# Softmax of a batch in six pieces, attention gathered further ahead, 128-row small matmuls, later fcW products, four result buffers

### What does this kernel compute?

```python
def gat_conv(x, src, dst, W, att_src, att_dst, bias):      # 10000 nodes, 20000 edges with both directions and loops
    h = (x @ W).reshape(N, HEADS, HID)                     # 4 heads of 256
    a_src = jnp.sum(h * att_src, axis=-1)
    a_dst = jnp.sum(h * att_dst, axis=-1)
    e = jax.nn.leaky_relu(a_src[src] + a_dst[dst], 0.2)
    m = jax.ops.segment_max(e, dst, num_segments=N)
    e = jnp.exp(e - m[dst])
    s = jax.ops.segment_sum(e, dst, num_segments=N)
    alpha = e / (s[dst] + 1e-16)
    out = jax.ops.segment_sum(alpha[:, :, None] * h[src], dst, num_segments=N)
    return out.reshape(N, HEADS * HID) + bias
# the edges given (10000 random in both directions and 10000 loops, sorted by dst) get 10000 loops more
h = relu(gat_conv(layernorm(x), src, dst, W1, ...))        # x 10000 x 512, W1 512 x 1024
h = relu(gat_conv(h, src, dst, W2, ...))                   # W2 1024 x 1024
x = x + h @ fcW + fcb                                      # fcW 1024 x 512
# then, on layernorm(x): gate logits by gate_w (512 x 8), 8 Sinkhorn rounds over 10000 tokens,
# the top 1250 tokens of each expert, those with a gate over 0.5 multiplied by its 512 x 512 matrix,
# added up by token, divided by (count + 1), and added to x
```

### What does the change do?

The softmax of a batch is cut into six stages instead of four: the second and the third are halved, and from the seventh batch on the batch starts two steps earlier. GpSimd gathers attention rows up to 17 tiles ahead instead of 14. The matmuls that used 64, 32 or 1 rows use 128, with zeros in what was not there. The product of a piece of fcW with the gate matrix comes one step later. In layer 2 the results go round four buffers instead of two; the bias rows' tile, free by then, holds two of them.

```diff
-        one_rows = sbg("one_rows", [2 * C1, P], F32R)
-        one_zero = sbg("one_zero", [1, 2, HEADS], F32R)
+        one_rows = sbg("one_rows", [P, P], F32R)
+        one_zero = sbg("one_zero", [P, 2, HEADS], F32R)
...
+        out_stored = [sem(f"out_stored{n}") for n in range(4)]
...
+        def result_of(t):
+
+            return (result, bias_row)[t // 2 % 2][:, t % 2, :]
...
             if b < 3:
-                return ((-6, -5, -4, -3), (-4, -3, -2, -1), (-1, 0, 1, 1))[b][stage]
-            return BATCHES[b][0] - 6 + stage
+                return ((-6, -5, -5, -4, -4, -3), (-4, -3, -3, -2, -2, -1), (-1, 0, 0, 1, 1, 1))[b][stage]
+            if b < 6:
+                return BATCHES[b][0] - 6 + (0, 1, 1, 2, 2, 3)[stage]
+            return BATCHES[b][0] - 8 + stage
...
-                        sp.dma_start(out[t * P:t * P + rows, :], result[0:rows, t % 2, 0:D]).then_inc(stored[t % 2], 16)
-                        sp.dma_start(xn_rows[t * P:t * P + rows, :], result[0:rows, t % 2, D:2 * D]).then_inc(stored[t % 2], 16)
+                        sp.dma_start(out[t * P:t * P + rows, :], result_of(t)[0:rows, 0:D]).then_inc(out_stored[t % 4], 16)
+                        sp.dma_start(xn_rows[t * P:t * P + rows, :], result_of(t)[0:rows, D:2 * D]).then_inc(out_stored[t % 4], 16)
...
-                    upto = min(i + 14, 3 * i + 12) + 1
+                    upto = min(i + 14 + min(3, max(0, (i - 8) // 4)), 3 * i + 12) + 1
...
-                        if stage == 1:
+                        if stage == 2:
                             exponentials(b)
...
-                fold(t.n - FOLD_STEP)
+                fold(t.n - FOLD_STEP - 1)
+                if t.n == NT - 1:
+                    fold(KH)
...
-                    pe.matmul(shares, hot_q[0:C1, g % 2, 0, :], beta_t[0:C1, s, 1, j, :, :].rearrange("p v h -> p (v h)"), start=False, stop=False)
-                    pe.matmul(shares, one_rows[0:1, :], one_zero[:].rearrange("p v h -> p (v h)"), start=False, stop=True).then_inc(own_summed, 1)
+                    pe.matmul(shares, hot_q[:, g % 2, 0, :], beta_t[:, s, 1, j, :, :].rearrange("p v h -> p (v h)"), start=False, stop=False)
+                    pe.matmul(shares, one_rows[:], one_zero[:].rearrange("p v h -> p (v h)"), start=False, stop=True).then_inc(own_summed, 1)
...
-                        elif stage == 2:
+                        elif stage == 3:
                             turn_counts(b)
-                        elif stage == 3:
+                        elif stage == 5:
                             turn_shares(b)
...
                     dve.tensor_tensor_scan(chained(run_max, m), gap[0:rows, 0:WINDOW], e, -BIG, ALU.add, ALU.max)
                     dve.drain()
+
+                def shift_by_top(b):
...
                     dve.scalar_tensor_tensor(chained(seg_sum, m), chained(seg_sum, m), 1e-16, weight_own, ALU.add, ALU.add)
                     dve.drain()
+
+                def divide_shares(b):
...
                     dve.reciprocal(chained(seg_sum, m), chained(seg_sum, m))
...
-                        if t >= 2:
-                            dve.wait_ge(stored[t % 2], 16 * ((NT + 1 - t % 2) // 2) + 32 * (t // 2))
+                        if t >= 4:
+                            dve.wait_ge(out_stored[t % 4], 32 * (t // 4))
...
-                        (pack_terms, shift_terms, find_shares, keep_shares)[stage](b)
+                        (pack_terms, shift_terms, shift_by_top, find_shares, divide_shares, keep_shares)[stage](b)
```

More of the change, by code:

```diff
@@ L333, in gnn_ffn_kernel @@
         m_msg = result[:, 1, :]
[L335 to L338, removed]
+        fcb_in = gathered[:, 0:D + EXPERTS]
+        fcb_rows = sbg("fcb_rows", [P, D + EXPERTS], F32R)
+        row_int = sbg("row_int", [P, 1], I32)
+        row_mask = sbg("row_mask", [P, 1])
+        first_row = sbg("first_row", [P, 1])
         x_plus = sbg("x_plus", [P, 2, D])
@@ L530, in by_node @@
             return bank((1, (2 * t + 1) % 3)[n])[:, 512 - 2 * HEADS:512]
+        def result_of(t):
+            return (result, bias_row)[t // 2 % 2][:, t % 2, :]
         def folded(c):
-            return bank(3 * (c % 2))[:, FOLDED + c // 2 * EXPERTS:FOLDED + (c // 2 + 1) * EXPERTS]
+            return bank(3 * ((c + 1) % 2) if c < KH else 0)[:, FOLDED + c // 2 * EXPERTS:FOLDED + (c // 2 + 1) * EXPERTS]
         def sums_of(half):
@@ L556, in stage_of @@
             if b < 3:
-                return ((-6, -5, -4, -3), (-4, -3, -2, -1), (-1, 0, 1, 1))[b][stage]
-            return BATCHES[b][0] - 6 + stage
+                return ((-6, -5, -5, -4, -4, -3), (-4, -3, -3, -2, -2, -1), (-1, 0, 0, 1, 1, 1))[b][stage]
+            if b < 6:
+                return BATCHES[b][0] - 6 + (0, 1, 1, 2, 2, 3)[stage]
+            return BATCHES[b][0] - 8 + stage
         def batches_at(i):
-            return [(b, stage) for b in range(len(BATCHES)) for stage in range(4) if stage_of(b, stage) == i]
+            return [(b, stage) for b in range(len(BATCHES)) for stage in range(6) if stage_of(b, stage) == i]
         def chained(a, m):
@@ L724, in gat_layer @@
                 if n == 0:
-                    sp.dma_start(fcb_in[:, 0:D], fcb.rearrange("(o n) -> o n", o=1).to_broadcast((2 * C1, D))).then_inc(small_in, 16)
+                    sp.dma_start(fcb_in[:, 0:D], fcb.rearrange("(o n) -> o n", o=1).to_broadcast((P, D))).then_inc(small_in, 16)
                     for m in range(2):
@@ L740, in gat_layer @@
                             att_store(1, part)
-                for m in range(2):
-                    sp.wait_ge(stored[m], 16 * (1 + 2 * n) * ((NT + 1 - m) // 2))
+                if n == 0:
+                    for m in range(2):
+                        sp.wait_ge(stored[m], 16 * ((NT + 1 - m) // 2))
+                else:
+                    for m in range(4):
+                        sp.wait_ge(out_stored[m], 32 * ((NT + 3 - m) // 4))
                 if n == 1:
@@ L1055, in normalised @@
                     act.wait_ge(scale_ready, t + 1)
-                    act.activation(result[:, t % 2, D:2 * D], result[:, t % 2, 0:D], ACT.Identity, bias=ln_scale[:, t, 1:2], scale=ln_scale[:, t, 0:1]).then_inc(xn2_ready, 1)
+                    act.activation(result_of(t)[:, D:2 * D], result_of(t)[:, 0:D], ACT.Identity, bias=ln_scale[:, t, 1:2], scale=ln_scale[:, t, 0:1]).then_inc(xn2_ready, 1)
                 def overfull_tile(t, rows, count, before_it, nth):
@@ L1709, in _ @@
             dve.wait_ge(small_in, 16)
-            dve.tensor_copy(fcb_in[:, D:D + EXPERTS], folded(KH)[0:2 * C1, :])
+            dve.tensor_copy(fcb_in[:, D:D + EXPERTS], folded(KH))
             for k in range(KH):
@@ L1716, in _ @@
             dve.wait_ge(consts, 2)
-            dve.tensor_scalar(row_int[:], part_no[0:2 * C1, :], C1 - 1, None, ALU.bitwise_and)
+            dve.tensor_scalar(row_int[:], part_no[:], C1 - 1, None, ALU.bitwise_and)
+            dve.tensor_scalar(first_row[:], part_no[:], 0.0, None, ALU.is_equal)
             dve.drain()
-            dve.tensor_copy(one_rows[:], ones[0:2 * C1, :])
+            dve.tensor_copy(one_rows[:], ones[:])
             dve.tensor_scalar(row_mask[:], row_int[:], 0.0, None, ALU.is_equal)
             dve.drain()
-            dve.tensor_scalar(one_zero[:, 0, :], ones[0:1, 0:HEADS], 1.0, None, ALU.mult)
-            dve.tensor_scalar(one_zero[:, 1, :], ones[0:1, 0:HEADS], 0.0, None, ALU.mult)
+            dve.memset(row_mask[2 * C1:P, :], 0.0)
+            dve.tensor_scalar(one_zero[:, 0, :], ones[:, 0:HEADS], first_row[:, 0:1], None, ALU.mult)
+            dve.tensor_scalar(one_zero[:, 1, :], ones[:, 0:HEADS], 0.0, None, ALU.mult)
+            dve.tensor_scalar(beta_t[:].rearrange("p s c j v h -> p (s c j v h)"), iota[:, 0:1].to_broadcast((P, 4 * BATCH_MOST * 2 * HEADS)), 0.0, None, ALU.mult)
+            dve.drain()
             dve.tensor_scalar(fcb_rows[:], fcb_in, row_mask[:, 0:1], None, ALU.mult)
@@ L1777, in shift_terms @@
                     dve.drain()
+                def shift_by_top(b):
+                    m = BATCHES[b][1]
+                    rows = m * HEADS
+                    e, mine = bank(7)[0:rows, WINDOW:2 * WINDOW], bank(7)[0:rows, 2 * WINDOW:3 * WINDOW]
                     dve.tensor_tensor_scan(backwards(chained(seg_max, m)), backwards(gap[0:rows, 1:WINDOW + 1]), backwards(chained(run_max, m)), -BIG, ALU.add, ALU.max)
@@ L1800, in find_shares @@
                     dve.drain()
+                def divide_shares(b):
+                    m = BATCHES[b][1]
+                    rows = m * HEADS
+                    weight, weight_own = expo[0:rows, 0, :], expo[0:rows, 1, :]
                     dve.reciprocal(chained(seg_sum, m), chained(seg_sum, m))
@@ L1901, in residual, with variance @@
                         dve.wait_ge(x_again_got[t % 2], 16 * (t // 2 + 1))
-                        if t >= 2:
-                            dve.wait_ge(stored[t % 2], 16 * ((NT + 1 - t % 2) // 2) + 32 * (t // 2))
```

(12 more changed lines are left out.)

### What did one profiled run look like?

One profiled execution on the slowest core, in us unless ns is written; L12 is line 12 of the kernel. 1 busy time (PEld: TensorE's weight loads), 2 busy tenths in 40 slices (PEclk: granted clock), 3 DMA queues, 4 the chain that ended last, 5 costly groups with the idle time before them and its releaser, 6 DMA issues.

```text
span 3270.4 us, 52412 instructions
## 1 busy us (share of the span) xinstructions
PE 2843.6 (87%) x18192; PEld 2639.0 (81%) x18193; DVE 2244.3 (69%) x5795; ACT 1121.1 (34%) x2044; POOL 1471.5 (45%) x1473
## 2 busy tenths in 40 slices
PE   8999997489999999999999468999999997117998
PEld 8999997379999999999999357888888886116776
DVE  6887782367766666666665468888878886787663
ACT  2222221133333333333332135555555553202233
POOL 6760121474443444344210665666666622005776
PEclk9999997689999999999999779999999998558999
DMA  3343552234344344434342234555555554105787
GB/s 114 121 130 126 149 154 71 68 98 115 99 122 118 103 119 118 103 115 114 115 107 84 80 106 150 164 185 175 170 164 175 163 181 150 51 0 107 136 143 131
DMA packets 219761, 400.17 MB, mean 122 GB/s; under 512 B 95782, under 2 KB 96054, under 8 KB 219488
## 3 DMA queue, kind: packets, MB, share of 16 engines
q1 hardware_dynamic: 139088, 261.43, 25.3%
q0 software_dynamic: 80400, 135.28, 18.6%
HBM read 290.20 MB, written 145.82 MB: 133 GB/s over the span
## 4 chain that ended last, share of the span: by engine, by line
PE 53%; DVE 17%; issue 8%; DMA 7%; POOL 6%; DVEq 6%; ACT 2%; SPq 1%; POOLq 1%; ACTq 0%
PE ps L1263 10%; PE ps L1265 9%; PE ps L1264 9%; DMA xn_rows<-result 5%; PE ps L1226 3%; PE ps L1228 3%; PE ps L1227 3%; PE ps L1290 3%; DVE act_lo L1880 2%; DVEq L1849 2%; POOL dst_att L834 2%; POOL src_att L834 2%; PE ps L1304 1%; PE ps L1305 1%; PE ps L1303 1%
## 5 line engine op out<-in xcount | busy, mean ns | idle before, releaser
L1263 PE MATMUL ps<-w_hi,act_hi 128*128 128x344 f32 x1896 | 621.9, 328 | 0.0
L1265 PE MATMUL ps<-w_hi,act_lo 128*128 128x344 f32 x1896 | 606.5, 320 | 0.0
L1264 PE MATMUL ps<-w_lo,act_hi 128*128 128x344 f32 x1896 | 605.5, 319 | 0.0
L834 POOL DMA_INDIRECT near_h<-h_rows,src_ok x158 | 160.3, 1014 | 599.3 <-DVEq L1849 562.2
L1277 PE MATMUL ps<-fc_hi,act_hi 128*128 128x256 f32 (+1 forms) x1264 | 387.4, 306 | 0.0
L834 POOL DMA_INDIRECT dst_att<-att_rows,dst_ok x316 | 344.8, 1091 | 88.7 <-issue 88.7
L834 POOL DMA_INDIRECT src_att<-att_rows,src_ok x316 | 307.1, 972 | 167.8 <-issue 95.6
L1045 ACT ACTIVATE act_hi<-ps 128x1024 fp32r<-128x1024 f32 x158 | 161.5, 1022 | 615.4 <-PE ps L1290 615.4
L1278 PE MATMUL ps<-fc_lo,act_hi 128*128 128x256 f32 (+1 forms) x1264 | 368.6, 292 | 0.0
L1279 PE MATMUL ps<-fc_hi,act_lo 128*128 128x256 f32 (+1 forms) x1264 | 368.5, 292 | 0.0
L1263 PEld LDWEIGHTS ps<-w_hi,act_hi 128*128 128x128 f32 x1896 | 357.3, 188 | 2.8
(11 more groups left out here) (386 smaller groups left out, 6235.6 us busy)
## 6 DMA issues: line engine op xcount, KB each, us to landing
own<-h_rows SPq DMA_DIRECT2D x158, 512.0 KB
h_rows<-h_out SPq DMA_DIRECT2D x79, 512.0 KB, 2.9
h_rows<-result SPq DMA_DIRECT2D x79, 512.0 KB
x_in<-in_x_dram SPq DMA_DIRECT2D x78, 256.0 KB
x_plus<-in_x_dram SPq DMA_DIRECT2D x78, 256.0 KB
out_dram<-result SPq DMA_DIRECT2D x78, 256.0 KB
xn_rows<-result SPq DMA_DIRECT2D x78, 256.0 KB
ew_raw<-in_L_ffn_experts_dram SPq DMA_DIRECT2D x8, 1024.0 KB, 13.2
```

The costliest lines, as they stand in the source:

```text
L834: pool.indirect_dma_start(out=to, out_offset=None, in_=rows_of, in_offset=bass.IndirectOffsetOnAxis(ap=index, axis=0), bounds_check=end, o ...
L1263: pe.matmul(cols, act_hi[:, g % 2, a], w2_hi[:, k, w], start=(k == 0), stop=False)
L1264: pe.matmul(cols, act_hi[:, g % 2, a], w2_lo[:, k, w], start=False, stop=False)
L1265: mm = pe.matmul(cols, act_lo[:, g % 2, a], w2_hi[:, k, w], start=False, stop=(k == KH - 1))
```

### How fast was the old version?

| | |
|---|---|
| time, median of three runs | 3267.12 us |
| profiled execution, its own time | 3272.16 us |
| its span | 3270.4 us |
| TensorE matmul busy | 2843.6 us (87%) |
| VectorE busy | 2244.3 us (69%) |
| ScalarE busy | 1121.1 us (34%) |
| GpSimd busy | 1471.5 us (45%) |
| mean granted TensorE clock | 0.924 |

### What did the forecast say?

The h1 stage and layer 1 were taken as TensorE-bound, layer 2 as paced by VectorE with TensorE close behind. 3267 - 29 - 48 - 5 to 10, less a little for new waits, was given as 3190 us, range 3150 to 3232.

### What happened to the run time?

The kernel now needs 3.3% less time.

The changed kernel took 3159.7 us (median of four runs, 3156.81 to 3160.84) beside 3266.94 us for the kernel before (four runs, 3258.81 to 3273.33). The ratio is 0.9672, with a 95% interval of 0.9649 to 0.9694: 107 us less. The predicted time was 3190 us, the range 3150 to 3232.

What follows compares the result with a forecast made beforehand.

Steps and rivals of the forecast that it cites:

- 128 rows: Small matmuls in the layers: they stream the same few columns; counted 0 in layer 1, no term in layer 2.
- the buffers alone: Layer 2: four result buffers give the store three steps instead of one, removing VectorE's store waits; about -45 to -50 us.
- new waits: Allowance in the sum, "a little", because x and own rows still have two buffers.
- The end of the first stage: End of the h1 stage: reading ScalarE's fcW copy one step later removes TensorE's waits; -25 to -34 us.
- The first layer: Layer 1: TensorE-bound, 400.00 us busy in 400 at clock 1.00, so nothing earlier on VectorE or buffers helps; 0 us.
- The second layer: Layer 2: paced by VectorE with TensorE close behind; 35.3 us of store waits in 580 go, about -45 to -50 us.
- Thinner stages: Layer 2: a batch's VectorE work is spread, not cut; fewer stalls and less half clock, -5 to -15 us.
- The side that hardly came: Slower side: layer 2's freed store wait becomes waits for ScalarE and GpSimd, low clock, longer set-up; about 3275 us, slower 0.04.

### Why was the prediction right in its range and wrong in its terms?

The change made the kernel 107 us faster (3159.7 us to 3266.94). The forecast was 3190 us, 77 us faster, with a range of 3150 to 3232. Most of the difference comes from three causes. At the end of the h1 stage TensorE no longer waits, with its clock at half in much of the time, for ScalarE's copy of a turned piece of fcW (46 us). Its small matmuls on 128 rows no longer interrupt the full-row ones, in both layers (14 us in the first). And the store of a result no longer holds VectorE in the second layer. Small matmuls and store together give the second layer 56 us with four softmax stages, and 49 as the changed kernel has it. The fourth part, thinner softmax stages with an earlier gather, gives nothing beside the other three.

The forecast total owes something to luck. In the second layer the sum came out only because a gain that was counted at nothing (128 rows) filled the place of one that was counted twice too large (the buffers alone). The 30 us by which the total was missed are about the two terms outside that layer: 17 us at the end of the first stage and 14 us in the first layer. The sum itself does not give 3190 either: 3267 - 29 - 48 - 5 to 10 is 3180 to 3185, and the rest was put on for new waits.

**The end of the first stage: right mechanism, too small.** The prediction took TensorE's waits from 500 to 590 us (17.2 us) and 15 to 17 us more for the half clock, 32 to 34 together, and put 29 into its sum. Measured: the first W2 product starts 46.4 us earlier, and with the product of an fcW piece put back into its old step alone it starts 45.6 us later again. The size failed in the window: the list of the whole kernel has eight waits with 26.2 us, and the first of them, 9.1 us long, ends at 497.6 us, ahead of the window. The other 20 us, a difference and not a reading, go with the clock. A step of this stretch took 13.68 us and takes 7.48 with nearly the same matmuls: 3.0 us less of waiting, and 3.2 less of busy time, at a granted clock of 1.00 instead of 0.75 (a mix of 1.2 and 2.4 GHz). Putting the stops back brought the low clock back, 0.73 to 0.81 in the same windows.

**The first layer: counted 0, measured -14.** The prediction read 400.00 busy us in 400 at full clock as a stage in which nothing was to be won, and said of the 128-row matmuls only that they stream the same few columns. Both are true, and the conclusion failed: a busy TensorE is not one that issues at its best. With 128 rows alone on the kernel before, the layer fell from 1145.0 to 1129.2 us; with narrow rows alone put back into the changed kernel it rose from 1131.0 to 1147.5. The undisturbed step is 14.08 us with narrow rows and 13.89 with full ones, in every kernel of this study. The time lies between the starts: around one 64-row matmul of the second layer they are 0.31, 0.32 and 0.22 us apart, with 128 rows 0.22, 0.12 and 0.12. The Trainium skill says in "TensorEngine Tiling (Array Packing)", "Key Properties", that a change of the tiling mode drains TensorE. The trace agrees in that one such visit costs 0.39 us; it does not show what TensorE does in that time.

**The second layer: the sum was near, by luck; the reason was not.** The prediction named VectorE as the pace and gave four buffers alone 45 to 50 us, and the rows nothing. (Scaled by its own rule, 35.3 us in 580 are 54 us in a layer of 893.5; the list of the whole kernel has 50.8 us.) In fact the layer had two limits of nearly the same size. TensorE's step on narrow rows was 9.35 us without a gap, and the store's way back to VectorE held the same steps: in one of 9.35 us TensorE is busy 9.35 us, and VectorE has waited 1.0 us for the store. The two can be taken apart, with four softmax stages throughout (the last cell is the changed kernel with its four stages and 14 tiles ahead put back; the change to the fcW pieces lies in the h1 stage and does not act here):

| second layer, first to last fcW product | two buffers | four buffers |
|---|---|---|
| narrow rows | 893.5 us | 872.5 us |
| 128 rows | 881.2 us | 837.9 us |

Four buffers alone give 21.0 us, 128 rows alone 12.3, both 55.6: 22 us more than the sum. With four buffers alone the undisturbed steps stand at 9.34 or 9.35 us, TensorE's floor; with 128 rows alone VectorE still waits 32.6 us for the store in 500 us, and only single steps come down to 8.64. Only both bring steps of 8.60 one after the other. The step that failed was to take a wait's full length as the gain: VectorE stood idle for the store 35.3 us in 580, but the next limit, TensorE's own step of 9.35 us on narrow rows, lay close under the step that the wait made.

**Thinner stages: counted -5 to -15, measured nothing beside the other parts, but 10 to 12 us without one of them.** With four stages and 14 tiles ahead put back into the changed kernel the time was 3151.74 us, a ratio of 0.9663 to the kernel before, beside 0.9672 for the changed kernel; in the traces the second layer is 6.9 us shorter with the four stages. Where one of the two other limits stands, the thin stages do pay. With narrow rows and four buffers the second layer takes 872.5 us with four stages and 862.2 with six; with 128 rows and two buffers it takes 881.2 with four and 869.7 with six (the kernels of a pair also differ in the step of the fcW pieces, which lies in the h1 stage). So the term was right in size for a kernel that keeps one of the limits, and fails for the one that was forecast.

The prediction had rightly said that the work is only spread. An explanation that fits all three pairs is the room in the steps that take the pieces; it is argued, not tested. In an undisturbed step of 8.63 us VectorE is busy 7.48 us with its drains not counted, so a piece makes its step longer, and eight steps of a batch take 80 to 82 us either way. A step that TensorE holds at 9.35 us, or the store wait holds, has more room. The 6.9 us are lost in the 13th to the 28th step of the layer, where the batches move ahead and the gathering gets its larger lead: 173.4 us with six stages, 163.4 with four. VectorE waits there three times for the power that GpSimd works out for the layer norm, 11.0 us in all, and GpSimd is the engine that gathers; with four stages these waits are not there. Thinner stages and earlier gather were never run one without the other, so which of them costs is open.

**The side that hardly came.** The danger named was that VectorE, full as it was, would turn the freed wait into waits for ScalarE and GpSimd, to 3275 us. Over the whole run VectorE's wait for GpSimd's power grew from 12.2 us in three waits to 23.1 in six, and in the second layer its wait for ScalarE's copy of the messages from 8.4 us to 15.0. That is far from the 85 us that would have been needed.

### What carries over to other kernels?

An engine that is busy all the time may still lose time between its instructions: compare start-to-start times around odd-shaped ones before a stage is called full. When two limits of nearly the same size hold the same steps, price each removal up to the next limit and expect the gain from both together. Spreading work over more steps gave 10 to 12 us here while another limit left slack in the receiving steps, and nothing when both limits were gone: read the engine's busy time in one undisturbed step of the kernel as it will be, not as it is.

### What did the runs show of the hardware that was not expected?

A matmul on fewer rows among full-row ones cost more than the same one on 128 rows. One 64-row matmul of 256 columns cost 0.39 us more than the same one on 128 rows (0.85 us from the start before it to the second start behind it, against 0.46); a 32-row and a 1-row matmul in a row cost 0.19 us a tile in the first layer; in the second layer two visits a tile, one of 32, 1 and 64 rows and one of 64, made the difference between steps of 9.35 and 8.60 us. The 64 rows of zeros more cost nothing that the trace shows: the 128-row matmul and its neighbours start 0.12 us apart. Other changes of rows, in the transposes of the softmax terms, stayed in both kernels and were not priced.

The granted clock was 0.73 over 30 us in which TensorE was busy 24.01 us and stopped for 3.0 us in each step of 13.7 us, after a first stop of 9.1 us. The same steps without the stops ran at 0.97 or more, with the same matmuls of 8 columns in them, so these alone do not lower the clock.
